# Expert outputs added straight into the output in memory, with the router weight in the copy out of PSUM

**Profiler page.** One profiled execution on the slowest core, in us unless ns is written; L12 is line 12 of the kernel. 1 busy time (PEld: TensorE's weight loads), 2 busy tenths in 40 slices (PEclk: granted clock), 3 DMA queues, 4 the chain that ended last, 5 costly groups with the idle time before them and its releaser, 6 DMA issues.

```text
span 716.3 us, 18314 instructions
## 1 busy us (share of the span) xinstructions
PE 618.0 (86%) x6327; PEld 487.1 (68%) x6328; DVE 483.6 (68%) x1171; ACT 414.8 (58%) x1028; POOL 160.7 (22%) x204
## 2 busy tenths in 40 slices
PE   1989999999999999999999655369999999999950
PEld 0657667676675775776766343269999999999950
DVE  4558568868778688688686756647566666666626
ACT  3377576575765766765757651045555555555527
POOL 2221311212202312112120000024333333333310
PEclk9999999999999999999999877569999999999995
DMA  8501011020020020100217210011111111111118
GB/s 280 174 31 59 1 41 36 1 74 3 1 75 1 2 75 2 43 33 1 74 35 280 77 38 29 15 39 44 44 51 51 44 44 52 50 45 44 51 63 318
DMA packets 28421, 43.38 MB, mean 61 GB/s; under 512 B 3833, under 2 KB 21057, under 8 KB 28353
## 3 DMA queue, kind: packets, MB, share of 16 engines
q1 hardware_dynamic: 23168, 31.69, 13.2%
q0 software_dynamic: 3840, 10.49, 4.6%
q10 hardware_dynamic: 1360, 0.53, 0.3%
HBM read 33.40 MB, written 9.44 MB: 60 GB/s over the span
## 4 chain that ended last, share of the span: by engine, by line
issue 51%; PE 31%; POOLq 12%; DMA 3%; DVE 2%; ACT 2%; DVEq 0%; SPq 0%; POOL 0%; ACTq 0%
PE psS L1293 11%; PE psO L1305 7%; PE proj L1305 7%; POOLq L551 5%; PE psT L1293 4%; POOLq L527 2%; PE proj L1281 1%; ACT weights L766 1%; POOLq L544 1%; POOLq L557 1%; DMA weights<-yrows 1%; POOLq L535 1%; POOLq L530 1%; DMA yrows<-early,yids 1%; DMA tables<-in_tables 1%
## 5 line engine op out<-in xcount | busy, mean ns | idle before, releaser
L1128 PE MATMUL proj<-weights 128*128 128x256 f16 (+1 forms) x960 | 139.8, 298 | 4.9 <-POOL weights L546 4.9
L699 ACT ACTIVATE early<-psS,negmax 128x512 f32<-128x512 f32 x128 | 88.2, 689 | 69.0 <-DVE negmax L972 68.2
L1128 PEld LDWEIGHTS proj<-weights 128*128 128x128 f16 x960 | 91.4, 99 | 44.4 <-issue 13.5
L694 ACT ACTIVATE early<-psT 128x512 f32<-128x512 f32 x128 | 76.2, 595 | 39.7 <-PE psT L1235 38.1
L741 ACT ACTIVATE early<-psS,b1cur 128x128 f32<-128x128 f32 x236 | 67.4, 370 | 39.3 <-PE psS L1293 39.3
L1235 PE MATMUL psT<-tables,early 128*128 128x128 f32 x512 | 82.4, 284 | 6.4 <-ACT early L694 5.8
L1293 PE MATMUL psS<-early 128*128 128x128 f16 x1416 | 87.5, 222 | 0.0
L972 DVE TENSOR_REDUCE negmax<-psS 128x1 f32<-128x512 f32 x128 | 81.9, 681 | 7.1 <-PE psS L1224 7.0
L1293 PEld LDWEIGHTS psS<-early 128*128 128x128 f16 x1416 | 83.0, 99 | 2.3 <-issue 0.3
L1235 PEld LDWEIGHTS psT<-tables,early 128*128 128x128 f32 x512 | 57.5, 143 | 34.8 <-issue 28.8
L1095 DVE TENSOR_SCALAR early<-early 128x512 f16<-128x512 f32 x78 | 34.3, 440 | 62.1 <-ACT early L741 56.8
(11 more groups left out here) (161 smaller groups left out, 942.2 us busy)
## 6 DMA issues: line engine op xcount, KB each, us to landing
stage<-in_W SPq DMA_DIRECT2D x24, 512.0 KB, 4.1
weights<-in_W SPq DMA_DIRECT2D x4, 1024.0 KB, 6.9
weights<-yrows SPq DMA_DIRECT2D x8, 512.0 KB, 7.5
xrows<-xhl SPq DMA_DIRECT2D x8, 256.0 KB, 2.3
out<-x_all SPq DMA_DIRECT2D x8, 256.0 KB, 3.9
x_all<-in_x SPq DMA_DIRECT2D x1, 1792.0 KB, 10.7
weights<-in_ctx SPq DMA_DIRECT2D x1, 1792.0 KB, 15.2
weights<-in_Wkv SPq DMA_DIRECT2D x2, 512.0 KB, 6.4
```

Source lines behind the costliest of these rows:

```text
L694: nc.scalar.activation(pT[:, j % 2, r], psT[i % TB][:], ACT.Copy).then_inc(pt_ready, 1)
L699: nc.scalar.activation(p[:, s % PB], psS[s % SB][:], ACT.Exp, bias=negmax[:, s:s + 1], accum_out=rowsum[:, t.parity, q, hh:hh + 1]).then_i ...
L1128: last = mm(out, left[:, a, c], right[:, b, c], start=(n == 0 and c == 0), stop=(n == 2 and c == KC - 1))
```

**Old kernel.**

| | us |
|---|---|
| device time, median of 3 | 718.23 (716.74 to 720.86) |
| profiled execution: its own time | 718.44 |
| its span in the profile | 716.3 |
| attention, 20 to 400: TensorE busy | 362.08 of 380.00, granted clock 1.00 |
| change of stage, 400 to 466: TensorE busy | 33.08 of 66.00, granted clock 0.68 |
| expert tiles, 471 to 690: TensorE busy | 217.81 of 219.00, granted clock 0.99 |
| last stage, 690 to 716.3: TensorE busy | 1.36 of 26.30; DMA engines busy 0.70 |

**Computes.**

```python
scores = xf @ Wr + br
_, top_idx = jax.lax.top_k(scores, K)            # K = 2 of E = 8
mask = one_hot(top_idx, E).sum(-2) > 0
router_weights = softmax(where(mask, scores, -inf), axis=-1)
h = gelu(einsum('td,edp->etp', xf, W1) + b1[:, None, :])
y = einsum('etp,epd->etd', h, W2) + b2[:, None, :]
out = einsum('te,etd->td', router_weights, y)
x = x + out.reshape(B, S, D)                     # x: the residual stream, after attention
```

**Change tried.**

- `yrows`, the read back, the scaling and the final addition are gone. The residual rows of a sequence are stored to the output beside its `xrows`, during attention, and each scatter is an indirect DMA with `compute_op=ALU.add` into the output.
- The router weights of all eight experts (8 numbers a token, times 1/(SW*SH)) are stored behind the token's row in `xrows`; the gather brings them, GpSimd copies them to `gkeep`, and the copy out of PSUM takes the column of the tile's expert as its scale.
- b2 is no longer added to the residual during attention (units GB and GY, with the transposes of g in GT). One matmul for each tile puts it in PSUM first: 16 rows, f16, high and low part.
- List entries are plain token numbers, so one list of places serves gather and scatter. The places in `PLAN` and `TASKS` are different.

```diff
 PLAN = {
-    "R3": (1.25, 1.25, 1.0), ... "V3": (1.25, 2.25, None), "LS": (3.5, None, 3.0), "GB": (5.5, None, 5.25), "TX": (4.5, 5.25, None),
+    "R3": (1.25, 1.75, 1.0), ... "V3": (1.0, 2.0, None), "LS": (3.5, None, 3.0), "TX": (5.25, 5.0, None),
...
-LISTED = ["LS", "GB"]
+LISTED = ["LS"]
@@ sync
             def store_rows(b):
-                sp.dma_start(xrows[b * N:(b + 1) * N, :]..., xhl[:]).then_inc(xrows_stored, 16)
+                sp.dma_start(xrows[rows, 0:D]..., xhl[:].bitcast(F32)).then_inc(xrows_stored, 16)
+                sp.dma_start(io["out"][rows, :]..., x_all[:, QT * b:QT * (b + 1), :]).then_inc(stored, 16)
+            def store_g(b):
+                sp.wait_ge(g_ready, b + 1)
+                sp.dma_start(xrows[b * N:(b + 1) * N, D:]..., g[:]).then_inc(g_stored, 16)
...
+            sp.wait_ge(stored, 16 * (B + 1))
             sp.wait_ge(y_scattered, 16 * WORK)
-            for b in range(B):
-                sp.dma_start(yback[:, QT * b:QT * (b + 1)], src).then_inc(y_back[b], 16)
-            for b in range(B):
-                sp.wait_ge(result_ready, b + 1)
-                sp.dma_start(io["out"][b]..., x_all[:, QT * b:QT * (b + 1), :]).then_inc(stored, 16)
-            sp.wait_ge(stored, 16 * B)
@@ gpsimd
+            def keep_g(w):
+                pool.wait_ge(x_gathered[w % 2], 16 * (w // 2 + 1))
+                G.tensor_copy(gkeep[:, w], xg[w % 2][:, D:]).then_inc(g_kept, 1)
+                pool.drain()
             def scatter_y(w):
                 pool.wait_ge(y_ready, 2 + w + 1)
                 if w >= 1:
                     pool.wait_ge(y_scattered, 16 * w)
                     pool.sem_inc(y_free, 1)
-                G.indirect_dma_start(out=yrows, out_offset=...yids[:, w:w + 1]..., in_=y[w % 2], in_offset=None)
+                G.indirect_dma_start(out=io["out"], out_offset=...xids[:, w:w + 1]..., in_=y[w % 2], in_offset=None, compute_op=ALU.add)
...
             for w in range(WORK):
+                if w + 2 < WORK:
+                    keep_g(w + 2)
                 if w + 4 < AHEAD:
                     gather_x(w + 4)
                 scatter_y(w)
@@ scalar
             def y_out(w, i):
+                e = act.value_load(etab[0:1, bass.ds(w, 1)], min_val=0, max_val=E - 1)
                 act.wait_ge(y_free, w + 1)
+                act.wait_ge(g_kept, w + 1)
                 act.wait_ge(y_filled, 2 + w + 1)
-                nc.scalar.activation(y[i], psY[i], ACT.Copy, scale=1.0 / (SW * SH)).then_inc(y_ready, 1)
+                nc.scalar.activation(y[i], psY[i], ACT.Copy, scale=gcols[:, bass.ds(act.snap(w * E + e), 1)]).then_inc(y_ready, 1)
-            for b in range(B):
-                ... nc.scalar.activation(yback[:, n, c, :], yback[:, n, c, :], ACT.Copy, scale=w_all[:, n, c:c + 1])
@@ vector
-                V.tensor_copy(gT[:], bank[0:E, 0:N]...)
-                elif u in ("GB", "GY"):
-                    freed(t, u, V.tensor_tensor(tiles, bank[:]..., tiles, ALU.add))
-            for b in range(B):
-                ... V.tensor_tensor(x_all[:, tiles, :], yback[:, tiles, c, :], x_all[:, tiles, :], ALU.add)
@@ tensor
                 elif u == "GT":
-                    pe.wait_ge(g_ready, t.b)
-                    for q in range(QT):
-                        tr(bank[0:E, q * P:(q + 1) * P], g[:, q], ident)
+                    pe.wait_ge(chosen_ready, t.b)
-                elif u in ("GB", "GY"):
-                    for q in range(QT):
-                        last = mm(bank[:, q * D:(q + 1) * D], gT[:, q], b2[:], start=True, stop=True)
             def down(w, i):
                 pe.wait_ge(y_ready, w + 1)
+                mm(psY[i], sel16[:, bass.ds(e, 1)].to_broadcast([2 * E, P]), b2hl[:], start=True, stop=False)
                 pe.wait_ge(hs_ready, 2 + w + 1)
```

More of the change, by code:

```diff
@@ L28 @@
 TOKENS = B * N
+out_rows = (TOKENS + P, D)
+XROW = D + E
 WORK = (TOKENS * TOPK - E) // P + E
@@ L36 @@
 TABLES = {"ident": P, "iota": E, "upto": E * E, "tiles16": PER, "works": AHEAD,
-          "nth": 1, "own": E, "padcol": 1, "tok": QT * TOPK, "tokstep": QT * TOPK, "eps": 4, "nhalf": 4}
+          "nth": 1, "own": E, "padcol": 1, "tok": QT, "sel": E, "lowrow": 1, "eps": 4, "nhalf": 4}
 SX, SW, SH = 64.0, 64.0, 32.0
@@ L47 @@
 PLAN = {
[7 rows of a table removed]
[6 rows of a table added]
 LATE_PLAN = dict(PLAN, **{
-    "RX": (9.5, 9.5, None), "RS": (12.25, None, 11.75), "GT": (17.5, None, 18.5)})
+    "RX": (9.5, 9.5, None), "RS": (13.25, None, 12.75), "GT": (17.5, None, 18.5)})
 TASKS = {
-    "stats": 0.75, "xhat": 2.5, "route": 5.0, "xn": 8.25,
-    "gap": 12.0, "weigh": 16.0, "sums": 5.0}
+    "stats": 0.75, "xhat": 3.0, "route": 5.0, "xn": 7.25,
+    "gap": 12.0, "weigh": 16.0, "sums": 5.5}
 LATE_TASKS = dict(TASKS, **{
-    "route": 5.75, "xn": 8.5, "gap": 14.5, "weigh": 14.5})
-SPLITS_AT = [1.75, 12.75]
+    "route": 6.75, "xn": 8.5, "gap": 14.5, "weigh": 14.5})
+SPLITS_AT = [2.5, 12.0]
 VALUES = ["V2", "V3"]
@@ L81 @@
 LAST_AT = planned(LATE_PLAN, VALUES, LISTED, OUT, SUMS, ROUTE)
-TAIL_AT = [(u, 0) for u in ("R3", "LS", "GB", "WO0", "WO1", "RX", "RS", "GT", "GY", "LZ")]
+TAIL_AT = [(u, 0) for u in ("R3", "LS", "WO0", "WO1", "RX", "RS", "GT", "LZ")]
 SB = 3
@@ L262, in build @@
         hs = [carve(early, FF).bitcast(F16).rearrange("p (s c n) -> p s c n", s=2, c=FC) for _ in range(2)]
-        xg = [carve(early, D).bitcast(F16) for _ in range(2)]
+        xg = [carve(early, XROW) for _ in range(2)]
         xgT = [carve(early, D).bitcast(F16).rearrange("p (s c n) -> p s c n", s=2, c=KC) for _ in range(2)]
@@ L273, in unsplit @@
             return stage[:, n % 2] if staged(e) else whole(e)[:, n * 1024:(n + 1) * 1024]
-        yback = weights[:, 0:2 * WEXP].bitcast(F32).rearrange("p (t k d) -> p t k d", t=TT, k=TOPK)
+        gkeep = carve(early, AHEAD * E).rearrange("p (w e) -> p w e", e=E)
         tables = sb("tables", [P, sum(TABLES.values())])
@@ L283, in build @@
         ident, iota, tiles16 = (table[n] for n in ("ident", "iota", "tiles16"))
-        works, nth, own, padcol, tok, tokstep, epsT, nhalf = (
-            table[n] for n in ("works", "nth", "own", "padcol", "tok", "tokstep", "eps", "nhalf"))
+        works, nth, own, padcol, tok, sel, lowrow, epsT, nhalf = (
+            table[n] for n in ("works", "nth", "own", "padcol", "tok", "sel", "lowrow", "eps", "nhalf"))
         upto = table["upto"].rearrange("p (a b) -> p a b", a=E)
@@ L289, in build @@
         br = sb("br", [P, E])
-        b2 = sb("b2", [E, D])
+        b2 = sb("b2", [2 * E, D])
+        b2hi = sb("b2hi", [2 * E, D], F16)
+        b2hl = sb("b2hl", [2 * E, D], F16)
+        sel16 = sb("sel16", [2 * E, E], F16)
         b1rows = oT[0:E * FC, 0, 0:P]
@@ L324, in build @@
         g = sb("g", [P, QT, E])
-        gT = sb("gT", [E, QT, P])
         carry = sb("carry", [P, E])
@@ L333, in build @@
         lists = sb("lists", [P, P])
-        w_all = sb("w_all", [P, TT, TOPK])
         room = xn[:].rearrange("p q d -> p (q d)")
@@ L344, in build @@
         etab = sb("etab", [P, AHEAD], I32)
-        yids = sb("yids", [P, AHEAD], U32)
         passed = room[:, 0:QT * TOPK * PER].rearrange("p (n t) -> p n t", n=QT * TOPK)
@@ L352, in build @@
         xids = wcol[:].bitcast(U32)
-        valf = room[:, 41:41 + AHEAD]
         zerof = room[:, 82:82 + AHEAD]
-        negf = room[:, 123:123 + AHEAD]
         proj = [psum(f"proj{i}", [P, 512]) for i in range(UB)]
@@ L365, in build @@
         psX = [t[:].bitcast(F16)[:, 0:2 * D] for t in proj[0:2]]
-        xrows = nc.dram_tensor("xrows", (TOKENS + P, 2 * D), F16, kind="Internal").ap()
-        yrows = nc.dram_tensor("yrows", (PAIRS + TOPK * P, D), F32, kind="Internal").ap()
+        xrows = nc.dram_tensor("xrows", (TOKENS + P, XROW), F32, kind="Internal").ap()
         consts_loaded = sem("consts_loaded")
@@ L402, in build @@
         egap_ready = sem("egap_ready")
+        chosen_ready = sem("chosen_ready")
         g_ready = sem("g_ready")
+        g_stored = sem("g_stored")
+        b2_hi = sem("b2_hi")
+        b2_ready = sem("b2_ready")
+        g_kept = sem("g_kept")
         pads_cleared = sem("pads_cleared")
@@ L430, in build @@
         y_free = sem("y_free")
-        y_back = [sem(f"y_back{i}") for i in range(B)]
-        result_ready = sem("result_ready")
-        y_scaled = sem("y_scaled")
         stored = sem("stored")
-        N_CONST = 7
+        N_CONST = 8
         block = ctx.enter_context(nc.Block())
@@ L456, in _ @@
             const(br[:], io["br"].rearrange("(a e) -> a e", a=1).to_broadcast([P, E]))
-            const(b2[:], io["b2"])
+            const(b2[0:E], io["b2"])
+            const(b2[E:2 * E], io["b2"])
             const(b1rows, io["b1"].rearrange("e (c p) -> (e c) p", p=P))
@@ L462, in _ @@
             sp.dma_start(xrows[TOKENS:, :], io["padrows"]).then_inc(pads_cleared, 16)
+            sp.dma_start(io["out"][TOKENS:, :], io["padrows"][:, 0:D]).then_inc(stored, 16)
             def load_part(e, n):
@@ L479, in store_rows @@
```

(85 more changed lines are left out.)

**After the run.** Slower: a run takes 1.5% more time than it did.

The changed kernel takes 729.79 us (728.65 to 730.10), beside 718.41 us for the kernel before in the same comparison: a ratio of 1.0151, 95% interval 1.0123 to 1.0178. It is slower by 11.4 us; 695 was forecast. The profiled execution has a span of 727.5 us, 11.2 more than before.

What follows compares the result with a forecast made beforehand. TensorE was taken to bound expert tiles and attention (busy 217.81 of 219.00 and 362.08 of 380.00 us), the last scatter's serial tail the end. 718.2 - 19.5 + 4.3 - 7 - 2 = 694, given as 695 us, between 686 and 706.

Steps and rivals of the forecast that it cites:

- ScalarE's new register load and GpSimd's small copy fall into idle time: Expert tiles: both added instructions were taken to run while their engines stand idle, so no time was added for them.
- The case in which the prediction saw the kernel end slower: Expert tiles: issue and landing of adding scatters reach 7 us, tiles go at 7, not 5.5; about 753 us; chance slower 0.08.
- the 4 for which there was said to be room: Expert tiles: scatters have a period of 5.5 us, so one that takes 4 us was said to fit.
- 0.109 us a tile, 4.3 us in all: Expert tiles: the b2 matmul counts as one more 256-column matmul a tile on busy TensorE, 39 x 0.109, plus 4.3 us.
- minus 19.5 us forecast: Kernel end: all 21 us of read back, scaling and stores drop, less 1.5 us for the last scatter's later landing.
- for which 1.5 was taken: Kernel end: a scatter that adds also reads its destination, so the last one was let land 1.5 us later.
- minus 9 us forecast together: Attention and change of stage: minus 7 us over the seven turns and minus 2 us in the change of stage.
- for which 7 was said: Attention turns: removed b2 matmuls, transposes of g and VectorE additions save 7 us after waits and new places eat some.
- for which 2 was said: Change of stage: the copy of gT, the GY unit and three small list operations leave a serial chain, minus 2 us.
- The ceiling of 12 us for the turns: Attention: removed b2 matmuls (10.9 us), transposes (3.5 us, about one eighth in the tail) and additions allow up to 12 us.

**Why the prediction was wrong.**

The main cause of the slower time: GpSimd's copy of 8 router weights, with the drain behind it (an instruction with which GpSimd waits for its own earlier work), between each scatter and the next gather. Before, a gather started 1.29 us after the scatter ahead of it and landed with 2.8 us to spare. In the changed kernel it starts 4.5 to 4.8 us after, every second gather lands only when TensorE already waits for it, and a tile takes 6.58 in place of 5.53 us. The stretch of the 39 tiles grew from 224.15 to 263.35 us. With that copy moved to ScalarE, and the drain gone with it, the stretch took 235.47 us, and 224.27 with the new b2 matmul left out as well. So the copy on GpSimd accounts for 27.9 us of the growth and the matmul for 11.2, and next to nothing is left over. In the time of the whole kernel, the copy moved to ScalarE gave 705.8 us in place of 729.8. With the copy and its drain alone put into the kernel before, it took 743.7 in place of 718.9.

- That "ScalarE's new register load and GpSimd's small copy fall into idle time", at no cost, is the step that failed, in its second half. GpSimd did stand idle before each scatter (126.6 us in all before the change), but the copy doesn't lie there: it lies behind the scatter, ahead of the gather, where only the gather's 2.8 us of slack were free. Nor does it cost its run time: 0.2 us by itself, 0.6 us behind an adding scatter's issue, and some 3 us until the next gather has landed. With the drain taken out, and the gather waiting for the copy by a semaphore, the kernel took 718.3 us. So the drain is about half of what the copy cost, and the rest stays with copy and gather on one engine. The Trainium skill, GPSIMD Engine Reference, section "When to use GPSIMD", says that the descriptors of DMAs issued there are generated by two of GpSimd's own cores. The trace agrees in so far as each such DMA holds GpSimd for 1.0 to 1.6 us, and as the copy, 0.21 us behind a plain scatter, ended 0.60 us after an adding scatter's issue had ended, 1.17 us after its own start. Without the drain 0.76 us remain between the copy and the gather, and the gather holds GpSimd 2.12 us in place of 1.1; what these consist of, no run splits.
- The case in which the prediction saw the kernel end slower, that the adding scatter takes so long that each waits for the one before, did not happen. It lands in 3.8 us, below the 4 for which there was said to be room. With the copy on ScalarE and the b2 matmul left out, a tile took 5.53 us with adding scatters, the same as with plain ones before. The gathered rows, 32 bytes longer than before, did no harm there either. The add costs only beside the copy: with plain scatters in its place the changed kernel took 712.6 in place of 729.8 us, as a gather then starts 3.26 us after a scatter and not 4.64, while the issue itself is only 0.6 us shorter. The Trainium skill, DMA: Bandwidth & Descriptors, section "Anatomy of one DMA — SWDGE (gpsimd) path", gives about 2.0 us plus bytes over 436 GB/s for a DMA issued from GpSimd; an estimate from it for 128 KB is 2.3 us. The plain scatter agrees with 2.42; the adding one, 3.8, lies 1.5 above, and there the measurement decides.
- The b2 matmul was sized at 0.109 us a tile, 4.3 us in all, from the rate of a long row of matmuls. This term was too small by more than half: its price is 0.31 us a tile. With the copy on ScalarE, leaving the matmul out gave 705.8 to 693.9 us, 11.8 us. In the chain it takes 0.21 us, twice its share by columns, and the 24 matmuls behind it take 2.73 in place of 2.62. In the changed kernel as measured it costs only about 2 us, since TensorE waits there anyway.
- The end: minus 19.5 us forecast, minus 17.6 measured. The read back, the scaling and the stores are gone as forecast, and an adding scatter lands 1.4 us later than a plain one, for which 1.5 was taken. Two small terms were left out. The last scatter now starts 2.36 us after its rows are ready, 0.96 before, as the one before it also lands later; and with a landing of 3.8 us the kernel ends some 0.7 us after it, which was put at nothing.
- Attention and the change of stage: minus 9 us forecast together, minus 10.4 measured. The last routing matmuls of the last turn came 9.1 us earlier (428.70 to 419.58), for which 7 was said, and what lies behind them up to the first gather got 1.3 us shorter, for which 2 was said. The ceiling of 12 us for the turns was read too high. Of the 10.9 us of b2 matmuls 4.1 ran behind the turns, where the granted clock is 0.61, and of the 3.5 us of transposes 1.2 did. That leaves 9.0 us in the turns, about as much as was saved. No run takes the removed work and the new places in `PLAN` and `TASKS` apart, so that this is the reason is argued and not shown.

With the copy on ScalarE and b2's matmul left out the kernel took 693.9 us. The b2 matmul adds 11.8 us to that and the copy on GpSimd another 24.0 (27.9 in the tiles, less 3.7 that the stretch behind the last tile is shorter with the drain in the loop, for a reason no run shows). Together this is 35.9 us, for which the prediction had 4.3.

**What to carry to other kernels.**

Idle time of an engine is only free at the place where it lies: before an instruction goes on an engine that also issues DMAs, look at which DMA stands behind it in program order, and how long that DMA's landing stays ahead of the engine that needs it (here 2.8 us). A small computation between two DMA issues on GpSimd should be priced at the growth from one issue to the landing of the next, about 3 us here (4.0 to 7.3 us with plain scatters, 4.8 to 7.6 with adding ones), and not at its 0.2 us of run time; ScalarE did the same copy in 0.23 us within its idle time. And a single small matmul put between long rows of matmuls cost 0.31 us here, not the 0.109 of its columns.

**What the runs showed of the hardware that was not expected.**

- A small copy of GpSimd (128x8, f32) between a scatter and a gather slows the gather, in one of two ways. With plain scatters and the drain, or with adding scatters and no drain, the gather itself holds the engine 1.8 to 2.2 us and lands after 3.6 to 4.0 us. With adding scatters and the drain the gap ahead of it is longer (2.35 us) and the gather nearly as before (1.1 us, landing after 3.0). With no copy between the DMAs it holds GpSimd 0.97 us and lands after 2.7 beside plain scatters, and 1.07 and 2.9 beside adding ones.
- An indirect scatter of 128 rows of 1 KB holds GpSimd 1.6 us with the add and 1.0 us without, and lands after 3.8 and 2.4 us. The DMAs issued by GpSimd came to 7584 packets with adding scatters and 3840 with plain ones, for the same 10.66 MB.
- A tile stage whose scatters add into memory ran at the very pace of one that writes plain rows, 5.53 us a tile, when GpSimd had only DMAs to issue and TensorE no b2 matmul.
